# Token mixing stage of a fused transformer kernel: f32 matmuls on row tiles in place of three stacked bf16 products

**Profiler page.** The page is one execution under the profiler, slowest core; times in us unless marked ns, Lnnn a source line. Parts: engine busy times, 40 slices in busy tenths (PEclk is TensorE's granted clock), DMA queues, the critical chain, the costliest instruction groups (busy, mean ns, idle before and its releaser), DMA issues. The chain is left out here.

```text
span 2762.5 us, 52420 instructions
## 1 busy us (share of the span) xinstructions
PE 2510.6 (91%) x18456; PEld 1101.7 (40%) x18456; DVE 1994.3 (72%) x5104; ACT 1485.0 (54%) x2543; POOL 415.7 (15%) x505
## 2 busy tenths in 40 slices
PE   7887759999999999998699999897789999699999
PEld 3323642333333333333433333566644444433333
DVE  5776769889888988984477776658777675366665
ACT  4322754777777777775144454334756767143443
POOL 1121310000000000003311112223101010411110
PEclk9998767999999999998599999655689999599999
DMA  2001550101010111122500000135532122701110
GB/s 86 16 16 29 179 178 13 34 27 36 25 36 25 36 33 28 36 50 44 115 16 20 18 15 21 47 89 143 189 109 84 63 86 44 151 18 26 31 24 12
DMA packets 233526, 155.21 MB, mean 56 GB/s; under 512 B 187617, under 2 KB 192546, under 8 KB 233042
## 3 DMA queue, kind: packets, MB, share of 16 engines
q1 hardware_dynamic: 220098, 123.57, 16.7%
q0 software_dynamic: 10368, 19.06, 2.4%
q10 hardware_dynamic: 2808, 9.22, 1.5%
HBM read 86.75 MB, written 65.09 MB: 55 GB/s over the span
## 5 line engine op out<-in xcount | busy, mean ns | idle before, releaser
L1758 DVE TENSOR_REDUCE att_mpart<-ps 128x1 f32<-128x512 f32 x1024 | 633.9, 684 | 55.5 <-PE ps L1578 50.4
L1716 ACT ACTIVATE att_p<-ps 128x704 f32<-128x704 f32 x768 | 546.6, 760 | 214.7 <-PE ps L1643 207.6
L1672 PE MATMUL ps<-att_p,att_v 128*9 128x352 f32 x3072 | 300.8, 462 | 0.1
L1578 PE MATMUL ps<-att_kT,att_qT 64*128 64x512 bf16 x1024 | 281.2, 386 | 21.1 <-DMA att_qz<-qt_d 8.4
L1643 PE MATMUL ps<-att_qT,att_kT 64*128 64x352 bf16 x1536 | 251.5, 317 | 7.3 <-ACT att_p L1716 6.9
L1372 DVE TENSOR_REDUCE cau_mpart<-ps 128x1 f32<-128x512 f32 (+5 forms) x384 | 193.2, 553 | 80.8 <-PE ps L1198 60.8
L2510 ACT ACTIVATE mo_act<-ps,mo_b 128x768 f32<-128x768 f32 x176 | 156.3, 901 | 132.3 <-PE ps L2392 128.8
L2663 DVE TENSOR_TENSOR mo_g<-mo_act,ps 128x768 f32<-128x768 f32 x176 | 167.5, 952 | 77.6 <-PE ps L2427 41.5
L1339 ACT ACTIVATE cau_p<-ps 128x704 f32<-128x704 f32 (+6 forms) x272 | 171.5, 660 | 82.4 <-PE ps L1257 49.8
L3062 ACT ACTIVATE mo_act<-ps 128x1024 f32<-128x1024 f32 (+1 forms) x108 | 102.9, 953 | 195.0 <-PE ps L2976 194.7
L1643 PEld LDWEIGHTS ps<-att_qT,att_kT 64*128 64x128 bf16 x1536 | 82.0, 93 | 272.7 <-issue 262.5
(11 more groups left out here) (448 smaller groups left out, 4271.6 us busy)
## 6 DMA issues: line engine op xcount, KB each, us to landing
qt_d<-pre_qT SPq DMA_DIRECT2D x8, 1056.0 KB, 4.3
kt_d<-pre_kT SPq DMA_DIRECT2D x8, 1056.0 KB, 6.8
att_kT<-kt_d SPq DMA_DIRECT2D x32, 264.0 KB, 2.8
att_qT<-qt_d SPq DMA_DIRECT2D x32, 264.0 KB, 3.0
cqt_d<-cpr_qT SPq DMA_DIRECT2D x8, 1056.0 KB
cau_qT<-cqt_d SPq DMA_DIRECT2D x16, 528.0 KB, 3.9
o_d<-att_o POOLq DMA_DIRECT2D x128, 37.1 KB, 2.7
cv_d<-cpr_v POOLq DMA_DIRECT2D x16, 288.0 KB, 6.0
```

The source lines that it names most:

```text
L1578: mm = pe.matmul(ps[:, bank, :], qT[half(s), u, j * P:(j + 1) * P], kT[half(s), u, c * BANK:(c + 1) * BANK], start=True, stop=not near)
L1672: mm = pe.matmul(ps[32 * cg:32 * cg + DV, 7, 0:TH], v[:, u, i, s, :], p[:, r, s, :], start=i < 2, stop=i == FULL - 1)
L1716: e = act.activation(p[:, n % PRING, :, :], ps[:, bank:bank + 2, 0:TH], ACT.Exp)
L1758: red = dve.tensor_reduce(mpart[:, j, s, c:c + 1], ps[:, bank, :], AX.X, ALU.max)
```

**Old kernel.**

| what | value |
|---|---|
| time, median of 3 runs | 2764.04 us (2763.9 to 2764.17) |
| profiled execution, span | 2762.5 us |
| TensorE busy | 2510.6 us (91%) |
| VectorE busy | 1994.3 us (72%) |
| ScalarE busy | 1485.0 us (54%) |
| GpSimd busy | 415.7 us (15%) |
| TensorE busy, 60 to 80 us | 19.08 of 20 us, granted clock 1.00 |
| VectorE busy, 60 to 80 us | 13.81 of 20 us |
| TensorE busy, 180 to 200 us | 13.25 of 20 us, granted clock 0.93 |
| TensorE busy, 200 to 220 us | 18.36 of 20 us, granted clock 0.82 |

**Reference program.**

```python
def _L0_tok_ref(x_batched, d_gamma_batched, Wq, bq, Wk, bk, Wv, bv, Wo, bo, prelu_a):
    T, D_IN, D_INT, D_OUT, B = (1024, 64, 64, 64, 8)
    x = x_batched.reshape(x_batched.shape[0], T, D_IN)
    q = x @ Wq + bq
    k = x @ Wk + bk
    v = x @ Wv + bv
    scores = jnp.einsum('btd,bsd->bts', q, k)
    retained = jnp.einsum('bts,bsd->btd', d_gamma_batched * scores, v)
    y = retained @ Wo + bo
    out = jnp.where(y >= 0, y, prelu_a * y)
    return out
...
h = _L0_tok_ref(x, ...)              # (8, 1024, 64)
h = jnp.concatenate([h, txt], axis=1)
h = h + _L0_attn_ref(_layernorm(h), ...)   # and three further blocks
```

**Patch.** Everything is in `token_mix`. The bf16 parts, their buffers, and the instructions that make them are gone, on GpSimd entirely. `x` is turned in f32 with two row tiles of 128 tokens side by side, so that even and odd row tiles lie in partitions 0 to 63 and 64 to 127 of `xT`. Queries are one pair of f32 matmuls on 64x64 quarters of the array, keys a pair on two row halves with the weights doubled, so that every key is in both partition halves. The scores of a key tile are two f32 matmuls of 64 rows, one for each half of the queries, each in its row half of the array and its own PSUM bank; one VectorE product of 1024 columns follows. The order of the loads of the decay matrix and of the stores changes too.

```diff
-    place = {"activate": 1, "y_turn": 2, "x_turn": 3, "qk": 5, "v": 9, "rest": 7, "stack": 10}
-    ACC, SIDE = (2, 3), (5, 6, 7)
-    QK_BANK, V_BANK = (7, 5, 6, 7), 5
+    place = {"activate": 1, "y_turn": 2, "x_turn": 1, "q": 3, "k": 5, "v": 6}
+    ACC, SIDE = (4, 5), 6
...
         def _(pool):
             enter(pool, const, "pool")
-            def front(b, par):
-
-                pool.wait_ge(S["hi_made"], b + 1)
-                pool.tensor_tensor(xrest[:, :, :], x[:, par, :, :], xs[:, :, 0, :], ALU.subtract).then_inc(S["rest_made"], 1)
-                pool.wait_ge(S["mid_made"], b + 1)
-                pool.tensor_tensor(xs[:, :, 2, :], xrest[:, :, :], xs[:, :, 1, :], ALU.subtract).then_inc(S["low_made"], 1)
-
             build_constants(pool, const)
             tidy(pool, const)
-            front(0, 0)
-            by_two(pool, lambda b, par, first, last: None if last else front(b + 1, 1 - par))
...
+            def queries(b, par):
+
+                pe.wait_ge(S["xt_cp"], b + 1)
+                for r in range(2):
+                    mm = pe.matmul(ps[half(r), SIDE, :], wf[half(r), 0:C], xT[half(r), :], start=True, stop=True)
+                mm.then_inc(S["q_mm"], 1)
+
+            def keys(b, par):
+
+                pe.wait_ge(S["q_made"], b + 1)
+                at_least(pe, S["res_made"], b - 1)
+                for r in range(2):
+                    mm = pe.matmul(ps[:, SIDE + r, :], wf[half(r), 2 * C:4 * C], xT[half(r), :], start=True, stop=True)
+                mm.then_inc(S["k_mm"], 1)
 
             def values(b, par):
-                pe.wait_ge(S["qrest_made"], b * 4 + 2)
-                for t in range(nt):
-                    for n, (w, xx) in enumerate(((wA, x1), (wB, x1), (wC, x2))):
-                        mm = pe.matmul(ps[:, V_BANK, t * C:(t + 1) * C], xx[:, t * P:(t + 1) * P], w[:, V0:V0 + C],
-                                       start=n == 0, stop=n == 2)
+
+                pe.wait_ge(S["k_made"], b + 1)
+                for m in range(nt // 2):
+                    for r in range(2):
+                        mm = pe.matmul(ps[:, SIDE + r, m * C:(m + 1) * C], xT[half(r), m * P:(m + 1) * P],
+                                       wf[half(r), V0:V0 + C], start=True, stop=True)
                 mm.then_inc(S["v_mm"], 1)
...
-                at_least(pe, S["g_made"], b * NS + n - 1)
-                keys = slice((n // 2) * P, (n // 2 + 1) * P)
-                cols = slice((n % 2) * BANK, (n % 2 + 1) * BANK)
-                for x_, (k, q) in enumerate(((kA, q1), (kB, q1), (kC, q2))):
-                    mm = pe.matmul(ps[:, n % 2, :], k[:, par, keys], q[:, par, cols], start=x_ == 0, stop=x_ == 2)
+                at_least(pe, S["g_made"], n - 1)
+                for r in range(2):
+                    mm = pe.matmul(ps[:, 2 * (n % 2) + r, :], k[half(r), par, i % 2, (i // 2) * P:(i // 2 + 1) * P],
+                                   q[half(r), par, :], start=True, stop=True)
                 mm.then_inc(S["s_mm"], 1)
...
             def step(b, par, first, last):
-                for n in range(NS):
-                    scores(b, par, n + 2, last)
-                    if n % 2:
-                        weigh(b, par, n // 2)
-                    beside(b, par, first, last, n, end_parts, front_parts)
+                for i in range(nt):
+                    scores(b, i + 1, last)
+                    if not last:
+                        if i == place["k"]:
+                            keys(b + 1, 1 - par)
+                        if i == place["v"]:
+                            values(b + 1, 1 - par)
+                    weigh(b, i)
+                    if not last:
+                        if i == place["x_turn"]:
+                            x_turn(b + 1, 1 - par)
+                        if i == place["q"]:
+                            queries(b + 1, 1 - par)
+                    if not first and i == place["y_turn"]:
+                        y_turn(b - 1, 1 - par)
...
+                for i in range(nt):
+                    n = b * nt + i
+                    dve.wait_ge(S["s_mm"], n + 1)
+                    at_least(dve, S["pv_mm"], n - 1)
+                    dve.tensor_tensor(g[:, 2 * (n % 2):2 * (n % 2) + 2, :], ps[:, 2 * (n % 2):2 * (n % 2) + 2, :],
+                                      gamT[:, i, :].rearrange("p (r n) -> p r n", r=2), ALU.mult).then_inc(S["g_made"], 1)
+                    if not first and i == place["activate"]:
+                        activate(b - 1, 1 - par)
+                if not last:
+                    values(b + 1, 1 - par)
```

More of the change, by code:

```diff
@@ L230, in token_mix @@
         wf = nm.sb("wf", [P, V0 + C])
[L231 to L234, removed]
         bv = nm.sb("bv", [P, C])
         x = nm.sb("x", [P, 2, nt, C])
[L237 to L248, removed]
+        xT = nm.sb("xT", [P, BANK])
+        q = nm.sb("q", [P, 2, BANK])
+        k = nm.sb("k", [P, 2, 2, BANK])
         v = nm.sb("v", [P, 2, nt, C])
@@ L260, in token_mix @@
         gam_in = nm.sems("gam_in0", "gam_in1")
+        NS = 2 * nt
         GT = (*range(0, NS, 2), *range(1, NS, 2))
@@ L264, in token_mix, with half @@
         h_img = h_out.rearrange("(b n) c -> b n c", n=N)
[L266 to L273, removed]
+        def half(r):
+            return slice(r * C, (r + 1) * C)
         NW = 16 * 2
@@ L301, in _ @@
             load(0, 0)
-            for i in range(nt):
-                sp.dma_start(gam[:, i, :], a["L0_tok_d_gamma_batched"][i * P:(i + 1) * P, :]).then_inc(gam_in[i // 4], 16)
+            for i in (*range(0, nt, 2), *range(1, nt, 2)):
+                sp.dma_start(gam[:, i, :], a["L0_tok_d_gamma_batched"][i * P:(i + 1) * P, :]).then_inc(gam_in[i % 2], 16)
             load(1, 1)
@@ L309, in store @@
                     .then_inc(S["stored"], 16)
-            sp.wait_ge(S["rest_made"], 1)
+            sp.wait_ge(S["xt_mm"], 1)
             load(2, 0)
             sp.dma_start(h_img[:, TX:N, :], a["txt"]).then_inc(S["txt_out"], 16)
[L315 to L323, removed]
+            for b in range(B - 3):
+                sp.wait_ge(S["xt_mm"], b + 2)
+                load(b + 3, (b + 3) % 2)
+                store(b)
+            for b in range(B - 3, B):
                 if b == B - 2:
@@ L346, in x_turn @@
             def x_turn(b, par):
-                pe.wait_ge(S["low_made"], b + 1)
+                arrived(pe, x_in, b, par)
                 at_least(pe, S["v_made"], b)
-                at_least(pe, S["qrest_made"], b * 4)
-                for s in range(2):
-                    bank = ps[:, SIDE[s], :].bitcast(BF16)
-                    for t in range(nt):
-                        mm = pe.transpose(bank[:, t * P:(t + 1) * P], xs[:, t, 2 * s:2 * s + 2, :].rearrange("p s c -> p (s c)"),
-                                          const["eye16"][:, :])
-                    mm.then_inc(S["xt_mm"], 1)
@@ L373, in values @@
-            def values(b, par):
-                pe.wait_ge(S["qrest_made"], b * 4 + 2)
-                for t in range(nt):
-                    for n, (w, xx) in enumerate(((wA, x1), (wB, x1), (wC, x2))):
-                        mm = pe.matmul(ps[:, V_BANK, t * C:(t + 1) * C], xx[:, t * P:(t + 1) * P], w[:, V0:V0 + C],
-                                       start=n == 0, stop=n == 2)
+                for m in range(nt // 2):
+                    mm = pe.transpose(ps[:, SIDE, m * P:(m + 1) * P], x[:, par, 2 * m:2 * m + 2, :].rearrange("p s c -> p (s c)"),
+                                      const["eye"][:, :])
@@ new lines, in x_turn @@
+                mm.then_inc(S["xt_mm"], 1)
+            def queries(b, par):
[9 more added lines that the diff above has]
+                mm.then_inc(S["k_mm"], 1)
@@ L379, in values @@
+            def values(b, par):
+                pe.wait_ge(S["k_made"], b + 1)
+                for m in range(nt // 2):
+                    for r in range(2):
+                        mm = pe.matmul(ps[:, SIDE + r, m * C:(m + 1) * C], xT[half(r), m * P:(m + 1) * P],
+                                       wf[half(r), V0:V0 + C], start=True, stop=True)
                 mm.then_inc(S["v_mm"], 1)
@@ L383, in y_turn, with scores, weigh @@
                 pe.wait_ge(S["y_act"], b + 1)
-                for t in range(4):
-                    mm = pe.transpose(ps[:, 7, t * P:(t + 1) * P], yact[:, t * P:(t + 1) * P], const["eye"][:, :])
+                pe.wait_ge(S["v_made"], min(b + 2, B))
+                for m in range(nt // 2):
+                    mm = pe.transpose(ps[:, SIDE + 1, m * P:(m + 1) * P], yact[:, m * P:(m + 1) * P], const["eye"][:, :])
                 mm.then_inc(S["yt_mm"], 1)
[L388 to L393, removed]
+            def scores(b, i, last):
+                if i == nt:
                     if last:
                         return
-                    b, par, n = b + 1, 1 - par, n - NS
-                if n == 0:
-                    pe.wait_ge(S["stacks_made"], b * 4 + 4)
```

(151 more changed lines are left out.)

28 lines of the change are left out of this document (2 added, 26 removed).

**Predicted.** TensorE was taken to set the token mixing stage's pace, VectorE close behind; 24 + 7 x 20.9 + 16.8 = 187 us for the last sum instead of 253.2, 66 us less, gave 2698 us, between 2684 and 2722.

**After the run.** The kernel now needs 2.8% less time.

| what | before | after |
|---|---|---|
| time, median of 4 runs each | 2764.11 us (2763.90 to 2776.39) | 2689.39 us (2689.29 to 2690.04) |
| ratio after to before | | 0.9724, 95% interval 0.9698 to 0.9749 |
| profiled execution, span | 2762.5 us | 2687.5 us |
| last finished sum of the token mixing stage read | 253.2 us | 185.0 us |
| first score matmul of the next stage's attention | 404.6 us | 334.1 us |

The change makes the kernel 74.7 us faster (2764.11 less 2689.39). The traces differ by 75.0 us, of which 68.2 are there when the last image of the stage is summed. Another 2.3 come before the attention starts (70.5 in all), and the gain is 70.1 at the end of the first expert stage; 6.4 more come in the linear attention, where no instruction was changed, and the stages behind it give 1.5 back.

What follows compares the result with a forecast made beforehand.

Steps and rivals of the forecast that it cites:

- the two f32 row tiles run side by side: Token mixing scores: an f32 row-tile pair takes 1.06 us to the next f32 pair, as in the last stage.
- the failure of this step: Token mixing row tiles run one after the other: about 1 us more per pair, 10 an image, 2778 us; slower: chance 0.02.
- The prices: Token mixing after the change: first scores at 24 us, images of 20.9, the last 16.8, last sum at 187 us.
- The side work: Token mixing, per image: queries and keys 2 us, turns of x and y and the values 2.2 us together.
- VectorE would leave the pace: Token mixing: VectorE has 8 x 1.22 us plus about 2 us an image, no longer near the limit.
- waiting: Old token mixing image of 27.6 us: beyond 19.2 us of matmuls, the rest is splitting, projecting and waiting.
- the gain would pass to the end unchanged: Later stages, untouched, wait for token mixing's stores, so nearly all of its 66 us reaches the end: 2698 us.

**Why the prediction was right, and where it was not exact.**

**Main cause.** The kernel is 74.7 us faster (2764.11 to 2689.39 us), and 68.2 us are gained when the last image of the token mixing stage is summed. TensorE works 20.42 instead of 24.55 us on an image there and no longer waits 3.15 us for VectorE. 13.8 of the 68.2 us are gained by the first sum, 52.4 over the next six images and 2.0 in the last. Split by cause, 24.2 are the cheaper scores: with six bf16 score matmuls put back into the new kernel, and the parts still not made, the last sum came at 209.2 instead of 185.0 us (1.3 of these 24.2 lie ahead of its first score matmul). The other 44.0 are mostly the making of parts that fell away: TensorE's idle time, its projections in three matmuls each, the longer start, and a stall. With only VectorE's copies of parts left out of the old kernel its last sum came 21.2 us earlier, including most of that stall. The 44.0 also hold the change from two score banks to four and the new order of loads, which no run separates, and about 1.3 us that belong to the clock: in the trace of the old kernel the first score matmuls took 0.63 us each, and in one with GpSimd's fills moved, where the granted clock was higher, 0.38.

**That the two f32 row tiles run side by side** was the step that carried the sum, read from the last stage of the same program (1.06 us from one pair to the next kind). It held: 1.06 us again in the token mixing stage of the new kernel. With both score matmuls in the same row half, and nothing else changed, the pair took 1.91 us, the last sum came 54.6 us later, and the kernel took 2746.3 us beside 2758.7 for the old one: 54.6 of the stage's 68.2 us hang on it. That is more than the 24.2 us above because without the overlap the f32 pair (1.91 us) would be dearer than the six bf16 matmuls (1.40). The prediction priced the failure of this step at 1 us a pair and 80 us in all; at the measured 0.85 us the 80 pairs of scores, queries and keys would cost 68 us, an estimate, and just use up the gain of the stage. By the Trainium skill, "TensorEngine Tiling (Array Packing)", section "Theoretical Speedup", a contraction of 64 rows or less allows up to twice the speed. The trace agrees: 1.91 against 1.06 us is a factor of 1.8.

**The prices.** The sum was a start at 24 us, seven images of 20.9 and a last one of 16.8, so 187 us for the last sum. It came at 185.0, so the stage's gain was 68.2 us and not 66. Measured were a start at 24.5 us, a first image of 21.5, six of 20.42 and a last one of 16.46. A key tile was put at 2.0 to 2.06 us and took 2.07. The side work (queries, keys, values and turns) was put at 4.2 us and took 3.9 (20.42 less 8 x 2.07). A slip of adding also counts: 16.5 and 4.2 us make 20.7 and not 20.9, which over seven images is 1.4 us of the 2.1 that the last sum was off.

**That VectorE would leave the pace** held: it is busy for 11.40 of 20.42 us. Splitting its wide product into two of 512 columns left the interval at 20.42 us and the last sum at 185.3 us. So the one product of 1024 columns, a part of the change, has no share in the gain.

**What was called "waiting" and not priced.** The prediction let TensorE alone set the pace of the old kernel, with VectorE close behind. TensorE in fact stood idle for 3.15 of the 27.70 us of an ordinary image, and with VectorE's eight copies of parts left out, and TensorE's work the same within 0.2 us, the image took 25.32 us. The forecast did not suffer, since it added up the new image and did not subtract from the old. The prediction also took 27.6 us for an image from the average of the sums, which holds one long and one short interval; an ordinary image took 27.7. It named VectorE's copy of 4.69 us but gave it no price. With GpSimd's zero-fills moved away from it, the long interval fell from 35.77 to 28.01 us, so the stall was 7.8 us. The cause is GpSimd beside the copy, and not the fills as such: in an ordinary image the copy that ran beside a GpSimd subtraction of 1.15 us took 1.17 us, and the next two 0.28 and 0.29. Products that read PSUM took 0.69 us even beside the fills. By the Trainium skill, "SBUF — State Buffer", section "Who interferes with whom", a copy in VectorE's two-port mode and a GpSimd instruction exclude each other for a whole instruction, and a VectorE instruction outside these modes with at most one SBUF input does not contend. The trace agrees: the same kind of copy took 4.69 us beside fills of 4 us and 0.27 alone, as these lines of the old kernel show (the first is two fills, and the copy ended at 197.42 us, when the first of them was done).

```profile
193.34 7.95 POOL L785 MEMSET pre_qs<- 128x4608 bf16 x2
```

```profile
110.39 0.27 DVE L573 COPY mix_kC<-mix_kA 64x512 bf16<-64x512 bf16 x1
```

**That the gain would pass to the end unchanged** is the step that missed: 68.2 us at the last sum became 75.0. So the total of 2689.4 us was 8.6 under the forecast of 2698, although the last sum was only 2.1 off. The difference of 6.8 lies mostly in the linear attention, an untouched stage: 133.4 us before and 127.0 after, between the same two instructions, and the granted clock differed (mean 0.60 and 0.70). Nearly all of it falls in the last image of that stage: from the issue of the store before it to that of its own store 13.9 us passed before (1828.98 to 1842.91) and 8.1 after (1758.33 to 1766.46). There the last image's six f32 matmuls took 3.79 us in one trace and 1.99 in the other (timelines of before, then of after):

```profile
1838.32 3.79 PE L3349 MATMUL ps<-lin_qf,lin_cb 64*72 64x352 f32 x6 [0.39 <-DVE lin_cb L3422]
```

```profile
1763.67 1.99 PE L3257 MATMUL ps<-lin_qf,lin_cb 64*72 64x352 f32 x6 [1.03 <-DVE lin_cb L3330]
```

It is not a property of the change. The lines below give this whole stretch, with its length first and the granted clock third from the end, for five traces: the old kernel; the old kernel with GpSimd's fills moved; the new kernel; the new kernel timed again; and the new kernel with its product split, whose stage ended within 0.3 us of the new kernel's.

```profile
1718.90:1852.30 133.40, 119.52 (x524) 76.00 (x523) 75.55 (x353) 46.73 (x125) 28.23 (x27) 0.60 0.23 55
```

```profile
1705.60:1832.70 127.10, 106.19 (x524) 68.58 (x522) 74.98 (x353) 46.48 (x125) 28.24 (x27) 0.70 0.24 58
```

```profile
1648.80:1775.80 127.00, 105.66 (x524) 68.36 (x523) 75.06 (x353) 46.56 (x125) 28.24 (x27) 0.70 0.24 57
```

```profile
1650.80:1780.30 129.50, 116.51 (x524) 74.40 (x524) 75.08 (x353) 46.44 (x125) 28.22 (x27) 0.63 0.23 56
```

```profile
1647.60:1784.40 136.80, 124.64 (x524) 78.52 (x523) 75.55 (x353) 46.64 (x125) 28.21 (x27) 0.58 0.22 53
```

The length goes with the clock and not with the kernel. The new kernel timed again spread from 2690.9 to 2702.3 us, and side by side on that chip the gain was 69.1 us. So the two pairs gave 74.7 and 69.1 us, and that the first came out above the 68.2 us of the stage by as much as it did is chance. What decides the clock there in one execution or the other was not settled.

**What to carry to other kernels.**

Where TensorE sets the pace, compare forms of a matmul by the distance of starts in a trace that has the form, not by passes: an f32 pair on two row halves (1.06 us for 1024 columns) beat six bf16 matmuls (1.40 us). The work around the parts cost more here than that difference: 24 us of the gain were the scores, and most of the other 44 that work. An engine with a quarter of its time free can still hold up the busiest one if short work stands ahead of what the busiest engine waits for. Judge a change in an early stage by a milestone at that stage's end, since later stages moved the total by several microseconds on their own.

**What the runs showed of the hardware.**

Changing between row and column halves costs time. In the timeline after, a score pair (64x128 tiles) is followed by the key pair of the same kind and then by the weighing (128x64 tiles): the two take 1.92 us from 119.72 to 121.64, while a pair that is followed at once by the other kind takes 1.06. The pair followed by its own kind then takes 0.86, and the change of kind adds about 0.2 us. The first two score pairs of the stage, one right behind the other, give the same 0.86: they last 1.99 us together and one alone 1.13. By the Trainium skill, "TensorEngine Tiling (Array Packing)", section "Key Properties", changing the tiling mode drains TensorE. The trace agrees that a change costs time: from the weighing at 121.64 to the score pair at 122.65 it is 1.01 us, 0.15 more than the 0.86 (taking a weighing pair, which never stands next to another, to last as long as a score pair). With the 16 changes between scores and weighing in an image this is near 2.8 of the 20.42 us, an estimate from these distances that no run here took away.

The granted clock of an untouched stage differed between executions of one program, and its length with it: two traces of the new kernel had 127.0 us at a mean clock of 0.70 and 129.5 at 0.63. Whole executions differed by more: the kernel before spread from 2753.5 to 2767.3 us over 17 executions on one chip.
